# Causal convolution of a Mamba prefix: as matmuls with scaled weights, or as taps on a projection

## What was changed

For every stage, x is multiplied by W_in alone (a bank of 512 columns and 3 more of halo), ScalarE writes the first tap to `xc` and VectorE adds the other three in place; SiLU then reads `xc` from SBUF instead of PSUM. In stages 0 and 1 the two halves are projected in steps 0 and 2, for the own tokens in steps 1 and 3 of the last stage. `w_conv`, its GpSimd products and the load of `taps_bc` are gone. In steps 0, 1, 3, 6 and 7 of each stage the exponents go in two pairs of banks: ScalarE takes the exp of a pair in a call of its own, a pair's exponents wait only for the same pair of the unit before, and the sums of two units before are issued between the pairs. GpSimd waits only for the first pair in units of half 1. The core of the diff:

```diff
@@ -64,7 +64,10 @@
 BEHIND = 2
 
 
-AT_CONV = ((0, 0, 1, 1, 2, 2, 3, 3), (0, 0, 1, 1, 2, 2, 3, 3), (1, 1, 2, 2, 3, 3, 4, 4))
+IN_PAIRS = (0, 1, 3, 6, 7)
+
+
+AT_PROJECT = ((0, 2), (0, 2), (1, 3))
 AT_Z = 0
 AT_KEEP_Z = 0
 AT_SILU = (3, 3, 4)
@@ -237,7 +238,13 @@
         d_bank = [kd_banks[:, 2 + half] for half in range(NH)]
         b_bank = [row_banks[:, i] for i in range(4)]
         k_bank = [kd_banks[:, i] for i in range(2)]
-        fir_bank = [wide(kd_banks, 0), wide(kd_banks, 2)]
+        def fir_bank(c, half):
+            return wide(kd_banks, 2 * half if c == 0 else 0)
+
+        def moved(c, half, tap):
+            first = tap if c == SEG else HALO - tap
+            return fir_bank(c, half)[:, first:first + T]
+
         r_bank = k_bank[0]
         bc_bank = k_bank[1][:, 0:P]
         bc_turned_bank = k_bank[1][:, P:2 * P].rearrange("p (t n) -> p t n", t=TT)
@@ -399,37 +400,23 @@
         def _(pe):
             mm, turn = nc.tensor.matmul, nc.tensor.transpose
 
-            def conv(c, half, taps):
-
-                if (half, taps[0]) == (0, 0):
-                    if c == 1:
-                        pe.wait_ge(pre_loaded, 16)
-                        pe.wait_ge(wc_ready, NH)
-                        pe.wait_ge(fir[0], NTAP)
-                    if c == SEG:
-                        pe.wait_ge(x_loaded, 32)
+            def project(c, half):
+
+                if c == 1 and half == 0:
+                    pe.wait_ge(pre_loaded, 16)
+                if c == SEG and half == 0:
+                    pe.wait_ge(z_kept, NH)
+                elif c > 0 and half == 0:
                     pe.wait_ge(dt_ready, NH * c)
-                    pe.wait_ge(lag_ready, NH * min(c, N_PRE))
-                    pe.wait_ge(b_sides_ready, min(c, N_PRE))
-                if c == SEG and taps[0] == 0:
-                    pe.wait_ge(z_kept, half + 1)
-                for tap in taps:
-                    if c == SEG:
-                        moving = seg_t[:, tap:tap + T]
-                    else:
-                        first = OFF[c] + HALO - tap
-                        moving = pre_t[:, first:first + T]
-                    last = mm(k_bank[half], w_conv[:, tap, half * P:(half + 1) * P], moving,
-                              start=tap == 0, stop=tap == NTAP - 1)
-                if taps[-1] + 1 == NTAP:
-                    last.then_inc(conv_done[half], 1)
-
-            def project(half):
-
-                bank = fir_bank[half]
-                mm(bank[:, 0:T], w_in[:, half * P:(half + 1) * P], pre_t[:, 0:T], start=True, stop=True)
-                mm(bank[:, T:T + HALO], w_in[:, half * P:(half + 1) * P], pre_t[:, T:T + HALO],
-                   start=True, stop=True).then_inc(projected, 1)
+                    pe.wait_ge(lag_ready, NH * c)
+                    pe.wait_ge(b_sides_ready, c)
+                if c > 0 and half == 1:
+                    pe.wait_ge(fir[0], NTAP * (c + 1))
+                bank = fir_bank(c, half)
+                x, first = (seg_t, 0) if c == SEG else (pre_t, OFF[c])
+                by = w_in[:, half * P:(half + 1) * P]
+                mm(bank[:, 0:T], by, x[:, first:first + T], start=True, stop=True)
+                mm(bank[:, T:T + HALO], by, x[:, first + T:first + T + HALO], start=True, stop=True).then_inc(projected, 1)
 
             def z(half):
                 if half == 0:
@@ -511,15 +498,16 @@
                                     ident)
                 last.then_inc(u_pair_turned, 1)
 
-            def exponents_of(n):
+            def exponents_of(n, two):
 
                 tile, half = divmod(n, NH)
                 if n % UNITS < NH:
                     pe.wait_ge(lag_ready, n // UNITS * NH + half + 1)
                 if n == 0:
                     pe.wait_ge(a_diag_ready, 1)
-                pe.wait_ge(w_ready, n)
-                for q in range(NQ):
+                if n > 0:
+                    pe.wait_ge(w_ready, 2 * (n - 1) + two + 1)
+                for q in range(2 * two, 2 * two + 2):
                     at = slice(q * QP, (q + 1) * QP)
                     last = mm(row_banks[:, q], lag[at, half, tile * P:(tile + 1) * P],
                               a_diag[at, half].rearrange("p s c -> p (s c)"), start=True, stop=True)
@@ -674,16 +662,20 @@
             for n in range(N_UNITS + BEHIND):
                 c, j = divmod(n, UNITS)
                 if n < N_UNITS:
-                    exponents_of(n)
+                    exponents_of(n, 0)
+                if n < N_UNITS and j not in IN_PAIRS:
+                    exponents_of(n, 1)
                 if n >= BEHIND: sum_up(n - BEHIND)
+                if n < N_UNITS and j in IN_PAIRS:
+                    exponents_of(n, 1)
                 if n < N_UNITS and n % (2 * NH) == 0: turn_u_pair(n // (2 * NH))
                 if n >= N_UNITS: turn_own(n - N_UNITS)
                 if c < N_PRE:
                     if c + 1 == SEG and j == AT_Z:
                         z(0)
                         z(1)
-                    for step in range(NH * NTAP):
-                        if AT_CONV[c][step] == j: conv(c + 1, step // NTAP, range(step % NTAP, step % NTAP + 1))
+                    if j == AT_PROJECT[c][0]: project(c + 1, 0)
+                    if j == AT_PROJECT[c][1]: project(c + 1, 1)
                     if j == AT_RB[c]: r_and_bc(c + 1)
                     if j == AT_TURN_BC[c]: turn_bc(c + 1)
             skip()
@@ -751,20 +743,16 @@
                 act.wait_ge(a_done, 1)
                 nc.scalar.mul(a_neg[:, :, :], a_neg[:, :, :], -1.0).then_inc(a_done, 1)
 
-            def first_tap(half):
+            def first_tap(c, half):
                 act.wait_ge(loaded, 16)
-                act.wait_ge(projected, half + 1)
-                fn(xc[:, half, tokens(0)], fir_bank[half][:, HALO:HALO + T], ACT.Identity,
+                act.wait_ge(projected, NH * c + half + 1)
+                fn(xc[:, half, tokens(c)], moved(c, half, 0), ACT.Identity,
                    scale=fir_taps[:, half, 0:1]).then_inc(fir[half], 1)
 
-            def silu_first(half):
-                act.wait_ge(fir[half], NTAP)
-                x = xc[:, half, tokens(0)]
+            def silu_x(c, half):
+                act.wait_ge(fir[half], NTAP * (c + 1))
+                x = xc[:, half, tokens(c)]
                 fn(x, x, ACT.Silu, bias=conv_bias[:, half:half + 1]).then_inc(xc_ready, 1)
-
-            def silu_x(c, half):
-                act.wait_ge(conv_done[half], c)
-                fn(xc[:, half, tokens(c)], k_bank[half], ACT.Silu, bias=conv_bias[:, half:half + 1]).then_inc(xc_ready, 1)
 
             def silu_of_z():
                 act.wait_ge(z_kept, NH)
@@ -790,21 +778,27 @@
 
             def weights(n):
 
-                act.wait_ge(exponents_done, n + 1)
                 if n >= N_RING:
                     act.wait_ge(summed_up, n - N_RING + 1)
-                two = weight[:, 2 * (n % N_RING):2 * (n % N_RING) + 2]
-                fn(two.rearrange("p n t -> p (n t)"), row_banks[:, :, :].rearrange("p b t -> p (b t)"),
-                   ACT.Exp).then_inc(w_ready, 1)
+                if n % UNITS in IN_PAIRS:
+                    for two in range(2):
+                        act.wait_ge(exponents_done, 2 * n + two + 1)
+                        fn(weight[:, 2 * (n % N_RING) + two],
+                           row_banks[:, 2 * two:2 * two + 2].rearrange("p b t -> p (b t)"), ACT.Exp).then_inc(w_ready, 1)
+                else:
+                    act.wait_ge(exponents_done, 2 * n + 2)
+                    both = weight[:, 2 * (n % N_RING):2 * (n % N_RING) + 2]
+                    fn(both.rearrange("p n t -> p (n t)"), row_banks[:, :, :].rearrange("p b t -> p (b t)"),
+                       ACT.Exp).then_inc(w_ready, 2)
 
             def keep_weights(n):
                 act.wait_ge(w_turned, n + 1)
                 to = (gate_t[:, :], up_t[:, :], down_t[:, :, :].rearrange("p j d -> p (j d)"))[n]
                 nc.scalar.copy(to, k_bank[n % 2][:, 0:FP]).then_inc(w_kept, 1)
 
-            first_tap(1)
-            silu_first(0)
-            silu_first(1)
+            first_tap(0, 1)
+            silu_x(0, 0)
+            silu_x(0, 1)
             exp_tables()
             negative_a()
             exp_of(0, 0)
@@ -817,6 +811,8 @@
                 if n == AT_ABS:
                     act.wait_ge(wq, WQ_ABS - 1)
                     fn(q_m[:, 0:WCOLS], q_n[:, 0:WCOLS], ACT.Abs, scale=MAGIC).then_inc(wq, 1)
+                if j == AT_PROJECT[c][0]: first_tap(c + 1, 0)
+                if j == AT_PROJECT[c][1]: first_tap(c + 1, 1)
                 if j == AT_SILU[c]:
                     nc.scalar.preload_act_table_set("silu_and_others")
                     silu_x(c + 1, 0)
@@ -993,6 +989,14 @@
                     V.tensor_scalar(dt[:, half, tokens(c)], r_bank, dt_b[:, half:half + 1], LOGIT_MAX,
                                     ALU.add, ALU.min).then_inc(v_ready, 1)
 
+            def later_taps(c, half):
+
```

(43 more changed lines are left out.)

## What the kernel has to compute

```python
# x: (2, 2048, 128); D_MODEL 128, D_INNER 256, D_STATE 16, D_CONV 4
x_branch, z = split(x @ W_in)
xc = causal_conv(x_branch, conv_w)          # 4 taps, one filter per channel
xc = silu(xc + conv_b)
B, C, dt_raw = split(xc @ W_x)
dt = softplus(dt_raw + dt_bias)
A = -exp(A_log)
h = h * exp(dt * A) + (dt * xc) * B          # a scan over 2048 tokens
y = (h . C + xc * D) * silu(z)
x = layernorm(x + y @ W_out)
x = layernorm(x + ffn(x))                    # gated, FP4 quantise and dequantise of x, hidden and weights
```

## Where the time went without the edit

| what | value |
|---|---|
| time, median | 201.14 us |
| the profiled execution: its time; span of its slowest core | 201.64 us; 199.5 us |
| busy PE / DVE / ACT / POOL | 175.5 / 135.5 / 124.0 / 125.7 us |
| stretch 50 to 80 us (30 us): PE / DVE / ACT / POOL | 27.76 / 16.39 / 19.56 / 19.61 us |
| granted TensorE clock in that stretch | 1.00 |
| exponents start (unit 0, unit 8, unit 16) | 23.26, 52.94, 84.53 us |
| last sum of the prefix ends | 123.0 us |
| GpSimd's weighing, 24 calls, mean | 1820 ns |
| VectorE's weighing, 24 calls, mean | 1485 ns |

### Profiler output for the unedited kernel

One profiled execution on the slowest core, in us unless ns is written; L12 is line 12 of the kernel. 1 busy time (PEld: TensorE's weight loads), 2 busy tenths in 40 slices (PEclk: granted clock), 3 DMA queues, 4 the chain that ended last, 5 costly groups with the idle time before them and its releaser, 6 DMA issues.

```text
span 199.5 us, 2699 instructions; the slowest of 8 cores (197.4 to 199.5 us)
## 1 busy us (share of the span) xinstructions
PE 175.5 (88%) x942; PEld 76.6 (38%) x944; DVE 135.5 (68%) x200; ACT 124.0 (62%) x171; POOL 125.7 (63%) x119
## 2 busy tenths in 40 slices
PE   7995999995799997499999676689999999898992
PEld 2442432231133241132333134355555653644571
DVE  0588445259843529974341775999999999698963
ACT  2155165979544688635559794989999980045341
POOL 3558428967995435774261664679869899182354
PEclk9998899999999999999999999999999999999999
DMA  5950000000000000000000007055553643000001
GB/s 109 319 163 0 3 0 0 0 0 3 0 0 0 0 7 2 0 0 3 0 0 0 2 21 145 0 83 76 79 126 70 106 94 53 5 2 2 0 0 53
DMA packets 4989, 7.60 MB, mean 38 GB/s; under 512 B 560, under 2 KB 2160, under 8 KB 4976
## 3 DMA queue, kind: packets, MB, share of 16 engines
q1 hardware_dynamic: 4688, 7.16, 17.1%
q10 hardware_dynamic: 288, 0.27, 0.4%
HBM read 7.14 MB, written 0.29 MB: 37 GB/s over the span
## 4 chain that ended last, share of the span: by engine, by line
PE 46%; ACT 22%; DVE 10%; issue 10%; POOL 8%; DMA 3%; POOLq 0%; DVEq 0%; ACTq 0%
PE row_banks L524 10%; PE kd_banks L422 9%; ACT u_scaled L854 8%; PE kd_banks L538 7%; ACT weight L797 7%; ACT weight L837 6%; PE row_banks L490 5%; POOL weight L1277 4%; DVE lag L1092 3%; PE kd_banks L445 3%; DMA w_in<-in_w_in 3%; POOL dt L1293 2%; PE kd_banks L490 2%; PE kd_banks L510 2%; POOL u L1244 1%
## 5 line engine op out<-in xcount | busy, mean ns | idle before, releaser
L797 ACT ACTIVATE weight<-row_banks 128x2048 f32<-128x2048 f32 x24 | 45.0, 1876 | 34.6 <-PE row_banks L524 34.5
L1277 POOL TENSOR_TENSOR weight<-weight,u_side 128x512 f32<-128x512 f32 (+1 forms) x24 | 43.7, 1820 | 36.0 <-ACT weight L797 33.7
L1055 DVE TENSOR_TENSOR weight<-weight,kd_banks 128x1536 f32<-128x1536 f32 (+1 forms) x24 | 35.5, 1485 | 30.4 <-ACT weight L797 30.3
L1293 POOL TENSOR_TENSOR dt<-lag,xc 128x512 f32<-128x512 f32 x31 | 38.7, 1275 | 9.0 <-DVE lag L1092 6.2
L524 PE MATMUL row_banks<-a_diag,lag 32*128 32x512 f32 x192 | 27.4, 639 | 6.0 <-ACT weight L797 5.9
L611 PE MATMUL kd_banks<-dt,packed 128*128 128x512 f32 x64 | 30.0, 596 | 0.1
L538 PE MATMUL kd_banks<-weight,b_sides 128*32 128x512 f32 x192 | 25.4, 604 | 1.7 <-POOL weight L1277 1.7
L837 ACT ACTIVATE weight<-dt,a_neg 128x512 f32<-128x512 f32 x32 | 21.1, 710 | 0.0
L854 ACT ACTIVATE u_scaled<-u_tokens,b_tokens 128x256 f32<-128x256 f32 x46 | 19.7, 497 | 0.7 <-PE row_banks L568 0.5
L1092 DVE TENSOR_TENSOR_SCAN lag<-weight,h,kd_banks 128x512 f32<-128x512 f32 x16 | 20.0, 1259 | 0.0
L1092 DVE TENSOR_TENSOR_SCAN lag<-weight,h,row_banks 128x512 f32<-128x512 f32 x16 | 19.4, 1254 | 0.0
(11 more groups left out here) (148 smaller groups left out, 250.1 us busy)
## 6 DMA issues: line engine op xcount, KB each, us to landing
xc<-c_stage SPq DMA_DIRECT2D x16, 256.0 KB, 4.6
gate<-in_w_ffn SPq DMA_DIRECT2D x1, 560.0 KB, 7.3
taps_bc<-in_taps SPq DMA_DIRECT2D x2, 256.0 KB, 5.9
pre_t<-in_x_pre SPq DMA_DIRECT2D x1, 512.0 KB, 8.8
pre_t<-in_x_pre SPq DMA_DIRECT2D x1, 257.5 KB, 4.9
seg_t<-in_x_seg SPq DMA_DIRECT2D x1, 257.5 KB, 8.0
x_res<-in_x_rows SPq DMA_DIRECT2D x1, 256.0 KB, 8.6
out<-out_rows SPq DMA_DIRECT2D x4, 64.0 KB, 1.5
```

The source lines that it names most:

```text
L797: fn(two.rearrange("p n t -> p (n t)"), row_banks[:, :, :].rearrange("p b t -> p (b t)"), ACT.Exp).then_inc(w_ready, 1)
L1055: V.tensor_tensor(w, w, by, ALU.mult).then_inc(v_weighted, 1)
L1277: G.tensor_tensor(w, w, by, ALU.mult).then_inc(p_weighted, 1)
L1293: G.tensor_tensor(prod_at(s, half), h_at(s, half), c_row_at(s), ALU.mult).then_inc(prod_ready, 1)
```

## Timing with the edit

The edit cost 3.3% of the run time.

The changed kernel takes 207.66 us, the median of 4 runs (207.29 to 209.64), against 201.39 us (200.45 to 201.82) of the kernel before in 4 runs. The ratio is 1.033, with a 95% interval of 1.029 to 1.037: slower by about 6.3 us. Some executions of any kernel here are slowed on one die of the chip; the ratios leave them out, the medians and ranges do not.

A forecast was written before the change was run, and what follows sets the result against it. The prediction took TensorE to bound prefix steps with two taps, ScalarE those around table loads and SiLU. About 2 us plus twice 3.5 to 4 us, 9 us in all, less perhaps 0.5 us, gave 192.5 us (188 to 198).

The forecast's parts named there:

- a paired step: Prefix step with exponents in two pairs: two ScalarE half calls of about 1.08 us, so possibly about 2.2 us.
- half a microsecond for new waits: Whole kernel: a possible loss from new waits, subtracted from the 9 us gain.
- its only row for the exponents: TensorE's exponents in a prefix step: the profile reading of 1.14 us, taken with all four banks.
- 12 x (3.98 - 3.22) = 9.1 us: Prefix: cost of the convolution matmuls, from twelve steps with two taps (3.98 us) against steps without (3.22 us).
- 2 us and twice 3.5 to 4 us: Prefix gain by stage: about 2 us in the first, 3.5 to 4 us in each other, 9 us in all.
- ScalarE as the limit at this place: Prefix, around the table loads and SiLU: ScalarE is the limit before and after the change; no size given.
- 32 convolution instructions: Prefix, TensorE: all 32 convolution matmuls go, carried by twelve steps; six projections of about 1.1 us come back.
- the strongest way to a slower kernel: VectorE's taps delay sums, table load and SiLU some 3 us per stage, ending near 203 us; any slowdown over 0.5%: 0.07.

## Review

### Why the prediction was wrong

The prediction was 192.5 us (188 to 198), faster with a chance of 0.88. The kernel takes 207.66 us instead of 201.39 us. The prefix is meant below from its first exponents to the first transposed state, and the numbers at full clock are those of one core.

**The main cause: sums between two pairs of exponents keep the pairs from running side by side on TensorE.** The prediction let a paired step fall to about 2.2 us, two half calls of ScalarE, and priced the split at "perhaps half a microsecond for new waits" in all. For TensorE it had no price. The trace shows a pair of banks at 1.13 us and all four banks at 1.14 us, because the four banks' products use different rows of the array and overlap. The exponents' busy time over the kernel rose from 27.4 to 41.9 us at full clock. With the sums moved behind all four banks, and nothing else changed, the kernel took 195.94 us instead of 207.66 us. On a core at full clock the prefix shrank from 101.5 to 93.5 us by that, and the exponents' busy time from 41.9 to 33.9 us. With the pairs added alone to the kernel before, it took 209.59 us, and a step in which TensorE was full went from 3.98 to 5.02 us. So the step of the prediction that failed is the price of a paired step: it counted ScalarE's half calls, read from two rows, and took TensorE's part as if it shrank with them, although its only row for the exponents was that of all four banks.

**The convolution's removal was mis-sized.** The prediction gave it 12 x (3.98 - 3.22) = 9.1 us. With the pairs undone and the taps kept the prefix took 95.8 us against 99.9 us before, both at full clock: 4.1 us. By stage the gain was 0.4, 1.8 and 1.8 us, where the prediction had 2 us and twice 3.5 to 4 us for taps and pairs together. In that kernel's second stage three steps of exponents took 9.74 us (55.40 to 65.14) where they took 11.95 us (57.32 to 69.27), so some 0.74 us per step are there. But the next start came 5.8 us later instead of 5.1 us: two table loads of 1.28 us, 1.34 us of SiLU and 1.88 us of weights on ScalarE end last there, and TensorE's extra work had been hidden behind them. The prediction named ScalarE as the limit at this place and still counted the full price of the last taps. It also counted 32 convolution instructions, which leaves out the 16 of the own tokens; its sum goes by twelve steps and doesn't depend on that.

At full clock the prefix thus adds up: -4.1 us for the convolution, -2.3 us for the pairs as such, +8.0 us for the sums between them, which is 1.6 us, and 1.7 us were measured (99.9 to 101.5 us). Between the slowest cores of both kernels come 4.1 us of clock and 1.7 us of start on top, and 1.4 us less behind the prefix.

**The granted clock was left out.** TensorE waits 1.58 us for ScalarE in the last stage, 0.85 us before. On five of eight cores the clock then fell to 1.2 GHz for some 13.7 us, and core 0's prefix took 4.1 us longer than core 2's. With the wait filled by products of zeros no core had this long fall, and the kernel took 204.7 us: 3.0 us less. Before, two cores had a fall of 3.4 us, from about 122 us on, where their prefix had just ended. The clock also hid a part of the gain when the pairs were undone: one core ended at 193.2 us and the slowest at 199.8 us, for 201.17 us in all. Of these 6.6 us, 3.3 us are a longer prefix with stretches at half clock, and 3.1 us a later start.

**The start was given no term.** Removing the load of the broadcast taps brought the request for the 560 KB of feed-forward weights forward, next to the small load of parameters, and the first tap came at 9.0 instead of 7.6 us in the mean of the cores. With the unused load put back it came at 7.8 us, and the kernel took 205.99 us, 1.7 us less. That the weights crowd out the parameters is the likely way, and not shown.

**What held.** The fear named as the strongest way to a slower kernel, taps blocking VectorE's queue, isn't what happened: with all taps kept and the sums moved behind the four banks the kernel is 2.7% faster than before. That the 203 us of this fear lie nearer to the measured time than the forecast does is luck. Taps took 0.75 us as read, and half calls 1.02 us where 1.08 us was estimated. The part behind the prefix kept its time within 1.4 us.

### What to carry to other kernels

Before a batch of small-contraction matmuls is split, find out whether its members run side by side: if all of them take as long as half, the split costs the full time again, and work issued between the halves keeps them apart. A split for the consumer's sake can still pay when both halves stay next to each other in TensorE's order (2.3 us here). When work is taken off a full engine, look at what the engine then waits for: the gain ends at the next chain, and the waits can cost the clock on some of the cores, of which the slowest counts.

### What the runs showed of the hardware that was not expected

- Exponents of two banks (four instructions over 32 rows) took 1.13 us, those of four banks 1.14 us. Issued together but released apart, eight instructions took 2.04 us.
- A wait of 1.58 us amid TensorE work was followed on five of eight cores by 13.7 us at 1.2 GHz, on one by a fall of 3.4 us some 13 us later, and on two by no fall there. The same program thus ended its prefix at 126.5 us on one core and at 130.5 us on another.
- Removing a load whose data was no longer used delayed the first tap from 7.6 to 9.0 us in the mean of the eight cores, with the other loads requested in the same order but earlier.
